# First attention of a four-layer kernel: the order of ScalarE's, TensorE's and GpSimd's work within a step

## Chip, cores, metric

The kernel runs on one NeuronCore of a Trainium2 chip. The metric is the device time of one execution in microseconds, lower is better. Engines are named as in the profile: PE (TensorE matmul; PEld its weight loads), DVE (VectorE), ACT (ScalarE), POOL (GpSimd), SP (SyncE).

## What is computed

Two transformer layers with post-layer-norm, x of 4 x 512 x 512 floats. Only the first attention is touched by the change:

```python
q = (hidden_states @ Wq.T).reshape(B, Sq, H, HD).transpose(0, 2, 1, 3)    # H = 32, HD = 16
k = (hidden_states @ Wk.T).reshape(B, Sq, HKV, HD).transpose(0, 2, 1, 3)  # HKV = 8
...
draft = jnp.einsum('bhqd,bhkd->bhqk', qr, kr)                             # qr, kr: rotated
...
_, draft_indices = jax.lax.top_k(draft, num_remain)                       # num_remain = 128
mask = mask.at[b_idx, h_idx, s_idx, draft_indices].set(0.0)
mask = jnp.where(causal_future[None, None, :, :], neg, mask)
scores = jnp.einsum('bhqd,bhkd->bhqk', qr, kr) / np.sqrt(HD).astype(np.float32) + mask
attn = jax.nn.softmax(scores, axis=-1)
out = jnp.einsum('bhqk,bhkd->bhqd', attn, v)
```

Each query keeps its 128 largest scores among the keys that it may see. A dequantised feed-forward layer, a second attention with a window of 64, and a feed-forward layer with experts follow.

## The kernel before

`attend_layer0` handles 32 pairs of batch and key head, each with 4 query heads, in 16 turns of two pairs. A pair is four units, one for each tile of 128 query rows; a unit's scores are 4 heads x 128 rows x L keys, with L = 128, 256, 384 or 512 (`qt` = 0 to 3). So a turn is eight steps, and I call four steps (one pair) a half-turn. A unit of 128 keys (`qt` = 0) needs no search, as it keeps everything.

Each engine has its own program, an endless list of steps written out by hand: `turns(eng, step)` (L577) calls `step`, and each line `has(stage, ahead)` there runs a stage for the unit that lies `ahead` steps in front of the step's own. The order of these lines is the order in which the engine works; the engines meet only by semaphores, and an engine that waits holds up all that stands behind the wait. A unit n passes through these stages:

- PE `scores` (L623), ahead 6: waits until ACT has finished the exponentials of unit n - 1 (there is one score tile `ps_s`), multiplies, and adds the causal mask.
- DVE `statistics` (L695), ahead 6: row maxima (L700) and, for a searched unit, mean and variance (L703).
- ACT `exponentials` (L913): copies the scores to SBUF (L919) and takes exponentials (L922); both read `ps_s`.
- POOL `first_guess` (L846): from mean and variance a threshold for each row; many small operations, ending in L865.
- DVE `first_count` (L713), ahead 5: how many scores reach the threshold. POOL `move(0)` (L867): moves the threshold.
- ACT `count_scores(1)`, `(2)`, `(3)` (L926), ahead 4, 3, 2: counts again, each followed by POOL `move(1)`, `(2)`, `(3)`, ending in L897.
- DVE `select` (L721), ahead 1: waits for the last move, counts a last time (L709), corrects the choice with the next values, and leaves the kept exponentials (L769).
- PE `sum_unsure` (L672), ahead 1, and DVE `finish` (L798), ahead 0: rows that are unsure are done again (rare); the reciprocal of the row sums (L812) then signals `kept`.
- PE `turn(0)` to `turn(3)` (L638), ACT `probs_out(0)` to `(3)` (L940), PE `attend(0)` to `(3)` (L655): for each block of 128 keys the probabilities are transposed (L650), copied out of PSUM (L947) and multiplied with the values (L666). `turn(0)` waits for `kept`; there are two PSUM banks for the transposes. A unit has as many blocks as `qt` + 1.
- ACT `output` (L950): scales the result (L956), after the unit's last attend.

DVE's step is finish(u), select(u + 1), statistics(u + 6), first_count(u + 5); it is not changed. SP loads queries and keys ahead and is not changed. In words used below, select(1) is the select of a unit with `qt` = 1, step 3 the step whose own unit has `qt` = 3; in step 3 DVE runs finish(3), select(0) (a reciprocal only), statistics(1), and in the next step, 0, select(1), statistics(2), first_count(1).

Of the kernel before, what the change touches and what calls it, by code (L numbers as in the profile page):

```python
# [110 lines left out]
def start_ahead(eng, *groups):  # L111
    for g in groups:
        for s in (g if isinstance(g, list) else [g]):
            eng.sem_inc(s, START)
# [371 lines left out]
def attend_layer0(nc, a, ident, ident16, v_all, qT_dram, kT_dram, o_all):  # L486
# [18 lines left out]
    with ExitStack() as ctx:  # L505
# [94 lines left out]
        @block.sync  # L600
        def _(sp):
            for dst, src in ((mask32, "causal"), (guess, "guess"), (iota, "iota8")):
                sp.dma_start(dst[:], a[src]).then_inc(consts_in, 16)

            def load(i, s):
                for c in range(R0 // 2):
                    sp.dma_start(qT[:, s, c, :].bitcast(F32), qT_dram[bass.ds((i * 2 + c) * P, P), :]).then_inc(heads_in[s], 16)
                sp.dma_start(kT[:, s, :].bitcast(F32), kT_dram[bass.ds(i * P, P), :]).then_inc(heads_in[s], 16)

            load(0, 0)  # L610
            load(1, 1)
            with sp.Fori(1, TURNS) as ii:
                for s in range(2):

                    sp.wait_ge(scored, (ii - 1) * UNITS + (s + 1) * TT)
                    load(ii * 2 + s, s)

        @block.tensor
        def _(pe):
            start_ahead(pe, *attended)  # L620
            pe.wait_ge(consts_ready, 5)

            def scores(ii, u):  # L623
                s, qt = u // TT, u % TT
                n = ii * UNITS + u
                L = (qt + 1) * P
                if qt == 0:
                    pe.wait_ge(heads_in[s], 16 * (R0 // 2 + 1) * (ii + 1))
                pe.wait_ge(exped, after(n))
                for j in range(R0):  # L630
                    rows = slice(j % 2 * (P // 2), (j % 2 + 1) * (P // 2))
                    nc.tensor.matmul(ps_s[:, j, 0:L], qT[rows, s, j // 2, qt * P:(qt + 1) * P],  # L632
                                     kT[rows, s, 0:L], start=True, stop=False)
                for j in range(R0):
                    last = nc.tensor.matmul(ps_s[:, j, L - P:L], ident16[:], mask[:], start=False, stop=True)  # L635
                last.then_inc(scored, 1)

            def turn(kb):  # L638

                def stage(ii, u):  # L640
                    if kb > u % TT:
                        return
                    bank, c = chunk(ii, u, kb)

                    probs = exps[u] if u % TT == 0 else scores_sb[u]
                    if kb == 0:
                        pe.wait_ge(kept, ii * UNITS + u + 1)
                    pe.wait_ge(pT_out[bank], after(c))
                    for j in range(R0):
                        last = nc.tensor.transpose(ps_t[:, bank, j * P:(j + 1) * P],  # L650
                                                   probs[:, j, kb * P:(kb + 1) * P], ident[:])
                    last.then_inc(turned[bank], 1)
                return stage

            def attend(kb):  # L655

                def stage(ii, u):
                    qt, i = u % TT, ii * 2 + u // TT
                    if kb > qt:
                        return  # L660
                    bank, c = chunk(ii, u, kb)
                    if kb == 0:
                        pe.wait_ge(scaled, after(ii * UNITS + u))
                    pe.wait_ge(pT_out[bank], after(c + 1))
                    for j in range(R0):
                        last = nc.tensor.matmul(ps_o[:, j * HD0:(j + 1) * HD0], pT[:, bank, j * P:(j + 1) * P],  # L666
                                                v_all[:, i, kb, :], start=(kb == 0 and j == 0),
                                                stop=(kb == qt), skip_group_check=True)
                    last.then_inc(attended[bank], 1)
                return stage  # L670

            def sum_unsure(ii, u):  # L672
                if u % TT == 0:
                    return
                pe.wait_ge(rated, searched(ii, u) + 1)
                nc.tensor.matmul(ps_f[0:1, 0:R0 + 1], ones[:], unsure[:], start=True, stop=True)\
                    .then_inc(unsure_summed, 1)

            def step(has):
                has(scores, 6)  # L680
                has(turn(0), 0)
                has(turn(1), 0)
                has(attend(0), 0)
                has(turn(2), 0)
                has(attend(1), 0)
                has(turn(3), 0)
                has(attend(2), 0)
                has(attend(3), 0)
                has(sum_unsure, 1)

            turns(pe, step)
# [132 lines left out]
        def _(pool):  # L824
# [73 lines left out]
                return stage  # L898

            def step(has):  # L900
                has(move(3), 2)
                has(move(2), 3)
                has(move(1), 4)
                has(first_guess, 6)
                has(move(0), 5)

            turns(pool, step)
# [1 line left out]
        @block.scalar  # L909
        def _(act):  # L910
            start_ahead(act, exped, pT_out, scaled)

            def exponentials(ii, u):  # L913
                slot, qt, n = u % SLOTS, u % TT, ii * UNITS + u
                L = (qt + 1) * P

                act.wait_ge(stated, n + 1)
                if qt >= 1:
                    nc.scalar.activation(scores_sb[slot][:, :, 0:L], ps_s[:, :, 0:L], ACT.Copy).then_inc(copied, 1)  # L919
                for j in range(R0):  # L920
                    sums = {"accum_out": rsum[:, slot, j:j + 1]} if qt == 0 else {}
                    last = nc.scalar.activation(exps[slot][:, j, 0:L], ps_s[:, j, 0:L], ACT.Exp,  # L922
                                                bias=nmax[:, slot, j:j + 1], **sums)
                last.then_inc(exped, 1)

            def count_scores(c):  # L926
                def stage(ii, u):
                    slot, qt = u % SLOTS, u % TT
                    if qt == 0:
                        return  # L930
                    L = (qt + 1) * P
                    act.wait_ge(moved[c], searched(ii, u) + 1)
                    for j in range(R0):
                        last = nc.scalar.activation(junk_act[:, c - 1, j, 0:L], scores_sb[slot][:, j, 0:L], ACT.Sign,  # L934
                                                    bias=thr[:, slot, j:j + 1], scale=-1.0,
                                                    accum_out=count[:, slot, c, j:j + 1])
                    last.then_inc(counted[c], 1)
                return stage

            def probs_out(kb):  # L940
                def stage(ii, u):
                    if kb > u % TT:
                        return
                    bank, c = chunk(ii, u, kb)
                    act.wait_ge(turned[bank], c + 1)
                    act.wait_ge(attended[bank], after(c))
                    nc.scalar.activation(pT[:, bank, :], ps_t[:, bank, :], ACT.Copy).then_inc(pT_out[bank], 1)  # L947
                return stage

            def output(ii, u):  # L950
                slot, qt, i = u % SLOTS, u % TT, ii * 2 + u // TT
                bank, c = chunk(ii, u, qt)
                act.wait_ge(attended[bank], after(c + 1))
                act.wait_ge(kept, ii * UNITS + u + 1)
                for j in range(R0):
                    last = nc.scalar.activation(o_all[:, i, qt, j * HD0:(j + 1) * HD0],  # L956
                                                ps_o[:, j * HD0:(j + 1) * HD0], ACT.Copy,
                                                scale=rinv[:, slot, j:j + 1])
                last.then_inc(scaled, 1)

            def step(has):
                has(count_scores(3), 2)
                has(probs_out(0), 0)
                has(count_scores(2), 3)
                has(probs_out(1), 0)
                has(count_scores(1), 4)
                has(probs_out(2), 0)
                has(probs_out(3), 0)
                has(exponentials, 6)
                has(output, 0)  # L970

            turns(act, step)
# [970 lines left out]
```

## Time and profile before

| | |
|---|---|
| median of 3 runs | 4011.75 us (4011.46 to 4012.14) |
| profiled execution | 4013.03 us, span 4011.2 us |
| busy over the span | PE 3111.5 us (78%), PEld 2386.2 (59%), DVE 2315.8 (58%), ACT 1841.8 (46%), POOL 1351.3 (34%) |
| busy in 300 to 1800 us, first attention alone | DVE 1292.1, ACT 1148.9, POOL 1045.2, PE 919.3 of 1500 us |
| granted TensorE clock | 0.51 of full in 300 to 1800 us, 0.97 in 2400 to 4011 us |

The shares over the whole span mix stages with different limits: PE is the busiest engine of the later layers, where the first attention's DVE hardly works. A change to the first attention is read from its own stretch, and there from one half-turn, as the stretch repeats itself.

### The profile page before, as it was taken

How to read it: one execution, taken by the hardware profiler on the slowest of the kernel's cores; microseconds unless marked ns; L12 is line 12 of the kernel's file. 1: busy time of each engine (PE TensorE's matmuls, PEld its weight loads, DVE VectorE, ACT ScalarE, POOL GpSimd, SP SyncE). 2: the span in 40 equal slices, each digit the busy share in tenths (PEclk: the TensorE clock that was granted, in tenths of full speed). 3: DMA queues.
4: the chain of work that ended last, by engine and by line, in shares of the span. 5: the costliest groups of instructions: out<-in, count | busy, mean ns of one | idle time of the engine just before them, and what ended most of it. 6: DMA issues, size and time to landing. Idle time of an engine off the chain costs nothing. (4 is left out here: it accounts for less than half of the span.)

```text
span 4011.2 us, 52940 instructions
## 1 busy us (share of the span) xinstructions
PE 3111.5 (78%) x14329; PEld 2386.2 (59%) x14329; DVE 2315.8 (58%) x5976; ACT 1841.8 (46%) x4656; POOL 1351.3 (34%) x4924
## 2 busy tenths in 40 slices
PE   7626666466656666666689999899999999999977
PEld 5425555355555555555444444488888888888843
DVE  3378888888888888888751111233434434334355
ACT  3457787477877777777121000123223223232211
POOL 1157777477777777777000000010101101011000
PEclk9855555555555555555589999999999999999988
DMA  6500000000000000000120000000000000000000
GB/s 172 160 12 17 16 16 16 8 16 16 16 16 16 16 16 14 10 16 1 66 73 1 0 0 0 32 16 26 10 16 26 10 16 17 19 16 11 1 25 29
DMA packets 84847, 98.45 MB, mean 25 GB/s; under 512 B 4932, under 2 KB 62664, under 8 KB 82144
## 3 DMA queue, kind: packets, MB, share of 16 engines
q1 hardware_dynamic: 84708, 97.11, 7.6%
q14 instruction: 115, 0.94, 0.1%
q8 instruction: 24, 0.39, 0.0%
HBM read 67.73 MB, written 29.36 MB: 24 GB/s over the span
## 5 line engine op out<-in xcount | busy, mean ns | idle before, releaser
L934 ACT ACTIVATE a_junk_act<-a_scores,a_thr 128x256 bf16<-128x256 f32 (+2 forms) x1152 | 694.3, 616 | 79.2 <-POOL a_thr L897 79.2
L666 PEld LDWEIGHTS a_ps_o<-v_all,a_pT 128*128 128x128 f32 x2560 | 549.7, 320 | 195.3 <-issue 145.4
L666 PE MATMUL a_ps_o<-v_all,a_pT 128*128 (+1 forms) x2560 | 567.6, 366 | 125.8 <-ACT a_pT L947 124.5
L632 PE MATMUL a_ps_s<-a_kT,a_qT 64*128 64x384 f32 (+3 forms) x512 | 118.9, 562 | 501.6 <-ACT a_exps L922 488.3
L1545 POOL TENSOR_TENSOR a_probs<-a_probs,a_rinv 128x1024 f32<-128x1024 f32 x64 | 121.4, 1898 | 1117.6 <-DVE a_rinv L1571 1117.6
L709 DVE TENSOR_SCALAR_CACHE_REDUCE a_junk<-a_scores,a_thr 128x256 uint8<-128x256 f32 (+2 forms) x768 | 423.1, 605 | 62.3 <-POOL a_thr L897 50.2
L650 PE MATMUL a_ps_t<-ident_sb,a_scores 128*128 128x128 f32 x1152 | 290.5, 425 | 106.2 <-DVE a_rinv L812 100.6
L632 PEld LDWEIGHTS a_ps_s<-a_kT,a_qT 64*128 64x128 f32 x512 | 64.4, 308 | 514.5 <-ACT a_exps L922 491.0
L1368 PE MATMUL a_ps_p<-a_xT_high,a_w_low 128*128 128x512 f32 (+1 forms) x768 | 316.6, 412 | 6.9 <-DVE a_w_low L1556 6.9
L650 PEld LDWEIGHTS a_ps_t<-ident_sb,a_scores 128*128 128x128 f32 x1152 | 240.2, 239 | 115.0 <-DVE a_rinv L812 115.0
L1597 DVE TENSOR_TENSOR x_all<-a_ps_y,x_all 128x512 f32<-128x512 f32 (+1 forms) x128 | 88.5, 691 | 380.1 <-PE a_ps_y L1450 380.1
L1371 PE MATMUL a_ps_p<-a_xT_high,a_w_high 128*128 128x512 f32 (+1 forms) x768 | 301.2, 392 | 0.0
L1369 PE MATMUL a_ps_p<-a_xT_low,a_w_high 128*128 128x512 f32 (+1 forms) x768 | 300.6, 391 | 0.0
L1484 ACT ACTIVATE a_probs<-a_probs 128x1024 f32<-128x1024 f32 x64 | 67.8, 1060 | 497.6 <-DVE a_probs L1564 497.6
L922 ACT ACTIVATE a_exps<-a_ps_s,a_nmax 128x384 f32<-128x384 f32 (+3 forms) x512 | 235.7, 530 | 120.8 <-DVE a_nmax L700 120.8
L947 ACT ACTIVATE a_pT<-a_ps_t 128x512 f32<-128x512 f32 x320 | 182.1, 593 | 150.1 <-PE a_ps_t L650 150.1
L700 DVE TENSOR_REDUCE a_nmax<-a_ps_s 128x4 f32<-128x512 f32 (+3 forms) x128 | 190.2, 1486 | 102.3 <-PE a_ps_s L635 102.2
L1576 DVE TENSOR_TENSOR a_oT_low<-a_ps,a_oT_high 128x512 fp32r<-128x512 f32 x128 | 82.4, 686 | 267.9 <-ACT a_oT_high L1494 267.9
L934 ACT ACTIVATION_READ_ACCUMULATOR a_junk_act<-a_scores,a_thr 128x1 f32 x1152 | 233.2, 202 | 0.0
L769 DVE SCALAR_TENSOR_TENSOR a_scores<-a_exps,a_bound 128x384 f32<-128x384 f32 (+2 forms) x384 | 214.5, 612 | 0.0
L747 DVE SCALAR_TENSOR_TENSOR a_scores<-a_scores,a_thr,a_exps 128x384 f32<-128x384 f32 (+2 forms) x384 | 211.4, 612 | 0.0
L1446 PE MATMUL a_ps_y<-a_wo_high,a_oT_low 128*128 128x512 f32 x512 | 200.0, 391 | 2.5 <-DVE a_oT_low L1576 2.5
(218 smaller groups left out, 6769.8 us busy)
## 6 DMA issues: line engine op xcount, KB each, us to landing
qT_scratch<-p_turned SPq DMA_DIRECT2D x32, 512.0 KB, 3.5
a_qT<-qT_scratch SPq DMA_DIRECT2D x64, 256.0 KB, 2.7
a_loaded<-in_w1T SPq DMA_DIRECT2D x8, 1536.0 KB, 6.3
kT_scratch<-p_turned SPq DMA_DIRECT2D x16, 512.0 KB, 4.7
a_kT<-kT_scratch SPq DMA_DIRECT2D x32, 256.0 KB, 3.5
a_loaded<-in_wo1T SPq DMA_DIRECT2D x8, 1024.0 KB, 4.7
xT_all<-in_qw_gu SPq DMA_DIRECT2D x4, 1376.0 KB, 5.8
p_xT<-in_xT SPq DMA_DIRECT2D x16, 256.0 KB, 2.7
```

What stands on the lines that cost most here:

```text
L650: last = nc.tensor.transpose(ps_t[:, bank, j * P:(j + 1) * P], probs[:, j, kb * P:(kb + 1) * P], ident[:])
L666: last = nc.tensor.matmul(ps_o[:, j * HD0:(j + 1) * HD0], pT[:, bank, j * P:(j + 1) * P], v_all[:, i, kb, :], start=(kb == 0 and j == 0), ...
L700: last = nc.vector.tensor_reduce(nmax[:, slot, :], ps_s[:, :, 0:(qt + 1) * P], AX.X, ALU.max, negate=True)
L709: last = nc.vector.tensor_scalar(junk[:, u % TT if c == 0 else 0, j, 0:L], scores_sb[slot][:, j, 0:L], thr[:, slot, j:j + 1], None, ALU.is ...
L747: last = nc.vector.scalar_tensor_tensor(out=row, in0=row, scalar=thr[:, slot, j:j + 1], in1=exps[slot][:, j, 0:L], op0=ALU.is_lt, op1=ALU. ...
L769: last = nc.vector.scalar_tensor_tensor(out=scores_sb[slot][:, j, 0:L], in0=row, scalar=bound[:, j, 1:2], in1=row, op0=ALU.is_gt, op1=ALU. ...
L922: last = nc.scalar.activation(exps[slot][:, j, 0:L], ps_s[:, j, 0:L], ACT.Exp, bias=nmax[:, slot, j:j + 1], **sums)
L934: last = nc.scalar.activation(junk_act[:, c - 1, j, 0:L], scores_sb[slot][:, j, 0:L], ACT.Sign, bias=thr[:, slot, j:j + 1], scale=-1.0, ac ...
L1368: nc.tensor.matmul(ps_p[:, n % 2, :], w_low[:, k, cols], xT_high[:, k, b, :], start=(k == 0), stop=False)
L1369: nc.tensor.matmul(ps_p[:, n % 2, :], w_high[:, k, cols], xT_low[:, k, b, :], start=False, stop=False)
L1371: last = nc.tensor.matmul(ps_p[:, n % 2, :], w_high[:, k, cols], xT_high[:, k, b, :], start=False, stop=(k == KC - 1))
L1446: nc.tensor.matmul(ps_y[:, t % 2, :], oT_low[:, j, rows], wo_high[:, j, :], start=(j == 0), stop=False)
```

## The change

Three lists of steps are reordered; nothing else.

```diff
@@ PE @@
             def step(has):
-                has(scores, 6)
                 has(turn(0), 0)
                 has(turn(1), 0)
+                has(scores, 6)
                 has(attend(0), 0)
@@ POOL @@
             def step(has):
+                has(first_guess, 5)
                 has(move(3), 2)
                 has(move(2), 3)
                 has(move(1), 4)
-                has(first_guess, 6)
                 has(move(0), 5)
@@ ACT @@
             def step(has):
+                has(exponentials, 5)
+                has(probs_out(0), 0)
+                has(probs_out(1), 0)
                 has(count_scores(3), 2)
-                has(probs_out(0), 0)
+                has(probs_out(2), 0)
                 has(count_scores(2), 3)
-                has(probs_out(1), 0)
+                has(probs_out(3), 0)
                 has(count_scores(1), 4)
-                has(probs_out(2), 0)
-                has(probs_out(3), 0)
-                has(exponentials, 6)
                 has(output, 0)
```

A stage at the head of a step with ahead 5 has the same unit as at the end of the step before with ahead 6. So on ACT the exponentials of a unit now follow the output of the step instead of preceding it, and on POOL the first guess of a unit follows move(0) of the unit before.

ACT, step 3 of a turn, before: from the count of unit 1 (256 wide) to the exponentials of unit 1. The rows L945, L946, L932 and L917 are register and semaphore work of the waits.

```order
L934 ACTIVATE a_junk_act,a_count<-a_scores,a_thr 128x256 x4
L945 REGISTER_ALU
L947 ACTIVATE a_pT<-a_ps_t 128x512
L934 ACTIVATE a_junk_act,a_count<-a_scores,a_thr 128x384 x4
L947 ACTIVATE a_pT<-a_ps_t 128x512
L932 REGISTER_ALU
L934 ACTIVATE a_junk_act,a_count<-a_scores,a_thr 128x512 x4
L945 REGISTER_ALU
L946 REGISTER_ALU
L947 ACTIVATE a_pT<-a_ps_t 128x512 x2
L917 REGISTER_ALU
L919 ACTIVATE a_scores<-a_ps_s 128x1024
```

The same step of the change, from the exponentials of unit 0 at its head to the output's first rows:

```order
L922 ACTIVATE a_exps,a_rsum<-a_ps_s,a_nmax 128x128 x4
L945 REGISTER_ALU
L947 ACTIVATE a_pT<-a_ps_t 128x512 x2
L934 ACTIVATE a_junk_act,a_count<-a_scores,a_thr 128x256 x4
L945 REGISTER_ALU
L946 REGISTER_ALU
L947 ACTIVATE a_pT<-a_ps_t 128x512
L934 ACTIVATE a_junk_act,a_count<-a_scores,a_thr 128x384 x4
L947 ACTIVATE a_pT<-a_ps_t 128x512
L932 REGISTER_ALU
L934 ACTIVATE a_junk_act,a_count<-a_scores,a_thr 128x512 x4
L953 REGISTER_ALU
```

The count of unit 1 has moved from ahead of the first copy of the transposes to behind the second, and the output stands where the exponentials of unit 1 stood.

PE, step 3, before: the scores of unit 1 and then the transposes, attends and transposes of unit 3.

```order
L632 MATMUL a_ps_s<-a_kT,a_qT 128x256 x4
L635 MATMUL a_ps_s<-a_mask,ident_sb 128x128 x4
L647 REGISTER_ALU
L650 MATMUL a_ps_t<-ident_sb,a_scores 128x128 x8
L663 REGISTER_ALU
L664 REGISTER_ALU
L666 MATMUL a_ps_o<-v_all,a_pT 128x16 x4
L650 MATMUL a_ps_t<-ident_sb,a_scores 128x128 x4
```

The same place in the change:

```order
L647 REGISTER_ALU
L650 MATMUL a_ps_t<-ident_sb,a_scores 128x128 x8
L629 REGISTER_ALU
L632 MATMUL a_ps_s<-a_kT,a_qT 128x256 x4
L635 MATMUL a_ps_s<-a_mask,ident_sb 128x128 x4
L663 REGISTER_ALU
L664 REGISTER_ALU
L666 MATMUL a_ps_o<-v_all,a_pT 128x16 x4
L650 MATMUL a_ps_t<-ident_sb,a_scores 128x128 x4
```

The scores of unit 1 now stand between the first eight transposes of unit 3 and its first attend.

## Rows read from the trace of the kernel before

**Rows 1.** Windows: length, then busy PE, PEld, DVE, ACT, POOL; granted clock, DMA.

```profile
300.00:1800.00 1500.00, 919.33 (x4471) 795.60 (x4471) 1292.14 (x4003) 1148.88 (x3419) 1045.24 (x4236) 0.51 0.05 15
...
903.00:918.00 15.00, 13.38 (x60) 11.46 (x60) 10.73 (x39) 13.37 (x42) 11.13 (x48) 0.50 0.00 2
```

**Rows 2.** Waits, 300 to 1800 us: total us, times, longest.

```profile
PE a_ps_s L632 <- ACT a_exps L922: 417.7, 84, 9.2
...
DVE a_nmax L700 <- PE a_ps_s L635: 64.4, 29, 3.8
...
DVE a_junk L709 <- POOL a_thr L897: 43.1, 28, 1.7
```

**Rows 3.** Timeline of DVE, one half-turn: start, length, [idle before <- releaser].

```profile
903.42 0.18 DVE L812 RECIPROCAL a_rinv<-a_rsum 128x4 f32<-128x4 f32 x1 [0.70 <-DVE a_unsure_int L804]
...
903.70 1.22 DVE L700 TENSOR_REDUCE a_nmax<-a_ps_s 128x4 f32<-128x1024 f32 x1
...
907.24 0.48 DVE L709 TENSOR_SCALAR_CACHE_REDUCE a_junk<-a_scores,a_thr 128x256 uint8<-128x256 f32 x1 [1.51 <-POOL a_thr L897]
...
916.74 1.76 DVE L700 TENSOR_REDUCE a_nmax<-a_ps_s 128x4 f32<-128x1536 f32 x1 [2.20 <-PE a_ps_s L635]
...
919.75 0.46 DVE L709 TENSOR_SCALAR_CACHE_REDUCE a_junk<-a_scores,a_thr 128x256 uint8<-128x256 f32 x1
...
922.67 0.61 DVE L709 TENSOR_SCALAR_CACHE_REDUCE a_junk<-a_scores,a_thr 128x384 uint8<-128x384 f32 x1 [0.23 <-issue]
...
955.39 0.18 DVE L812 RECIPROCAL a_rinv<-a_rsum 128x4 f32<-128x4 f32 x1 [0.70 <-DVE a_unsure_int L804]
```

**Rows 4.** Timeline of ACT, step 3 of that half-turn.

```profile
902.02 0.55 ACT L934 ACTIVATE a_junk_act<-a_scores,a_thr 128x256 bf16<-128x256 f32 x1
...
904.81 0.60 ACT L947 ACTIVATE a_pT<-a_ps_t 128x512 f32<-128x512 f32 x1 [0.68 <-PE a_ps_t L650]
...
907.69 0.58 ACT L947 ACTIVATE a_pT<-a_ps_t 128x512 f32<-128x512 f32 x1
...
910.99 1.06 ACT L947 ACTIVATE a_pT<-a_ps_t 128x512 f32<-128x512 f32 x2
911.95 1.02 ACT L919 ACTIVATE a_scores<-a_ps_s 128x1024 f32<-128x1024 f32 x1
...
915.35 0.77 ACT L956 ACTIVATE x_all<-a_ps_o,a_rinv 128x16 f32 x4 [0.94 <-PE a_ps_o L666]
```

**Rows 5.** Timeline of PE, the same step.

```profile
901.57 0.79 PE L632 MATMUL a_ps_s<-a_kT,a_qT 64*128 64x256 f32 x4 [2.88 <-ACT a_exps L922]
...
903.65 1.97 PE L650 MATMUL a_ps_t<-ident_sb,a_scores 128*128 128x128 f32 x8 [0.74 <-DVE a_rinv L812]
905.46 1.89 PE L666 MATMUL a_ps_o<-v_all,a_pT 128*128 x8
907.18 1.09 PE L650 MATMUL a_ps_t<-ident_sb,a_scores 128*128 128x128 f32 x4
...
911.63 3.60 PE L666 MATMUL a_ps_o<-v_all,a_pT 128*128 x16 [0.48 <-ACT a_pT L947]
915.15 1.01 PE L632 MATMUL a_ps_s<-a_kT,a_qT 64*128 64x384 f32 x4
```

**Rows 6.** Timeline of POOL: first rows of move(3), move(1), first_guess and the next move(3).

```profile
904.39 0.19 POOL L886 TENSOR_SCALAR a_error<-a_count 128x4 f32<-128x4 f32 x1 [0.73 <-ACT a_junk_act L934]
...
911.42 0.19 POOL L886 TENSOR_SCALAR a_error<-a_count 128x4 f32<-128x4 f32 x1
...
915.08 0.20 POOL L855 TENSOR_TENSOR a_tmp<-a_stats 128x4 f32<-128x4 f32 x1
...
919.06 0.19 POOL L886 TENSOR_SCALAR a_error<-a_count 128x4 f32<-128x4 f32 x1 [0.42 <-ACT a_junk_act L934]
```

**Rows 7.** Transposes in this attention and in the second: count, busy us, mean ns.

```profile
L650 PE MATMUL a_ps_t<-ident_sb,a_scores 128*128 128x128 f32 x1152 | 290.5, 425 | 106.2 <-DVE a_rinv L812 100.6
...
L1398 PE MATMUL a_ps<-ident_sb,a_probs 128*128 128x128 f32 x512 | 68.9, 279 | 16.2 <-POOL a_probs L1545 16.2
```

## The prediction

> **What bounds the kernel now.** I read the profile by windows first. Only the first attention is edited; in its steady part, 300 to 1,800 us, DVE is busy 1,292 of 1,500 us, ACT 1,149, PE 919 at a granted clock of 0.51, POOL 1,045 [rows 1]. The reader should see that DVE is nearest to full, so the next question is what DVE waits for. The list of waits answers it: in the same stretch two of DVE's waits come once in each half-turn (four steps, one head): the maxima of a 384-wide unit on PE's scores, 64.4 us in 29, and the count of a 256-wide unit on POOL's threshold, 43.1 us in 28. PE's own waits for ACT's exponentials are far larger, 417.7 us in 84 [rows 2], but they cost nothing unless DVE ends up waiting.
>
> Last I read the timeline of one half-turn, engine by engine. I number steps by u mod 4 and units alike, so unit 1 is a 256-wide one. The reciprocals that end finish(3) stand at 903.42 and 955.39: a half-turn is 51.97 us [rows 3]. DVE is released late twice in it: 1.51 us before select(1) at 907.24, and 2.20 us before statistics(2) at 916.74 [rows 3]. Everything else on DVE is work or the short ends of finish. So 3.71 us is all that the half-turn could lose with DVE's work unchanged, and the two waits are where the change must be costed. Both stand between finish(3) and statistics(2).
>
> The first wait's chain starts on ACT: count_scores(3) of unit 1 begins at 902.02, before the probabilities of step 3 [rows 4]; POOL's move(3) begins at 904.39 [rows 6]; DVE's select(1) at 907.24. From the start of that count to select(1) it is 5.22 us. The second wait's chain is: finish(3), PE's transposes at 903.65, ACT's four copies and two counts, the exponentials of unit 1 from 911.95 to 914.41 (0.94 us idle before 915.35) [rows 4], PE's scores(2) at 915.15 [rows 5], statistics(2) at 916.74.
>
> **The change, part by part.** No instruction is added, removed or resized; DVE's order and SP's are untouched. Everything is worked out from the same finish(3), 903.42.
>
> *ACT, count_scores(3) behind two copies.* In step 3 the count of unit 1 used to stand ahead of probs_out(0); now it stands behind probs_out(0) and probs_out(1), and those need the transposes of unit 3, which need finish(3). The first copy cannot start before 904.81 as now. The second has to wait for the other four transposes: eight take 1.97 us, four 1.09 [rows 5], so it starts about 0.9 us later, at 905.7, and the count at 906.2 (a copy takes about 0.5 of ACT's time: two of them end at 911.95 after starting at 910.99 [rows 4]). By the same 5.22 us, select(1) then starts at 911.4 instead of 907.24. The 1.51 us wait grows by 4.2.
>
> *PE, scores behind turn(0) and turn(1).* In step 3 this puts scores(1) behind finish(3) too. The transposes still start at 903.65; scores(1) at 905.46, where the attend stood [rows 5]. The 384-wide scores take 1.59 us from 915.15 to DVE's start at 916.74; the 256-wide one has 0.79 us of matmuls against 1.01, so about 1.4. DVE's statistics(1) starts at 906.85 instead of 903.70 and ends near 908.9. Alone this would cost 1.6 us; here it is covered, because select(1) cannot start before 911.4. On PE scores(1) delays what is queued behind it by 1.2 us (1.4 less the 0.16 by which 905.46 lies before the end of 903.65 plus 1.97). Attend(0) goes to 906.65, turn(2), 1.72 behind it, to 908.4, and the third copy of ACT, which follows the start of its transposes by 1.16 as the first does (904.81 less 903.65), to 909.5.
>
> *ACT, output ahead of the exponentials.* From the third copy on ACT has: copy and count of unit 2, 2.88 us (904.81 to 907.69), copy and count of unit 3, 3.30 (907.69 to 910.99) [rows 4], ending at 915.7; then output(3), 0.77, which used to come after the exponentials. It needs the last attend: by the present spacing that starts some 3.5 us behind turn(2) (911.63 less 907.18, without the waits) and ends 3.60 later, at 915.5, just in time. The exponentials of unit 1 take 2.46 and end at 918.9, and PE and the start of DVE add 0.06 and 1.59: statistics(2) starts at 920.5 instead of 916.74, **3.8 us later**. The other condition is earlier: select(1) from 911.4, and 7.30 us long (907.24 to 914.54), ends at 918.7. So the later one sets it.
>
> *POOL, first_guess ahead of the moves, one step later.* In step order it is an exchange with move(0) alone. Unit 1's first guess stood directly behind move(1) of unit 3 already, as unit 0 has no move(0), and still does. That move starts after the count that ends at 915.8, so near 916.1; move and gap are 3.66 (911.42 to 915.08), the guess 3.56 (to 0.42 before 919.06) [rows 6]. The guess ends near 923.3; the first count that reads it was at 919.75 and is now wanted at 923.55. Covered, by 0.25 us. Select(2), at 922.67 before and 926.5 now, needs the move behind it, 2.85 long by the first one: 926.1. Covered, by 0.4. If that cover fails, the excess is paid in every half-turn.
>
> *What gains.* Exponentials no longer hold the transposes back in steps 1 and 2, and ACT is free of output earlier. DVE has no wait there (the only two are above), so I count that at nothing: the engine that would be released is not the late one, and DVE's 38.65 us from statistics(2) at 916.74 to the next finish(3) at 955.39 run on with no wait but finish's own.
>
> **Sum.** Per half-turn 3.8 us, all in waits of DVE. Statistics(2) follows a finish(3) for u from 4 to 120 in fours: 30 times. The 31st has no statistics left; its loss lies between 0 and 4.2, taken as 0. 30 times 3.8 is 114. The profiled execution took 4,013.03 us, its span 4,011.2; it becomes 4,127. The median of the runs, 4,011.75, lies 1.3 lower: 4,126. About 0.2%, 8 us, is what a measurement of this kernel can tell from no change. For the range: if overlap hides ACT's longer chain, only select(1) is left: 7.3 behind 911.4 is 2.0 us a half-turn, 60 in all, 4,072.
>
> **Rivals.**
> - *Only the select(1) path counts* (the chain of copies is shorter than I add up, say because the transposes slip ahead): 4,072. For it: 1.8 us between the two conditions. Against it: ACT is in one piece from 904.81 to 914.41 now. Chance 0.10.
> - *POOL falls behind.* Its move beside select(1) takes 3.66 where the one beside statistics takes 2.85 (904.39 to 907.24), a factor 1.28. If first_guess and the next move stretch so, that is 1.0 and 0.8, less the 0.4 of cover: 1.4 more, 42 in all, 4,168. It decides from the point where first_guess falls beside select(1) instead of statistics(2). Chance 0.09. The Trainium skill (GPSIMD Engine Reference, Specifications) says GpSimd shares its SBUF interfaces with VectorE and contends with instructions that have two SBUF inputs; the longer move beside select's two-input passes agrees [rows 6], and by that rule first_guess, beside statistics that read PSUM, keeps 3.56 us and the sum stays at 114.
> - *The clock rises.* In the new step 3 PE runs unbroken from 903.65 to about 915.5. At the full clock a transpose takes 279 ns (mean) against 425 here [rows 7], a third less; of 7.4 us of PE work in the chain (1.81, 1.2, 1.72, 1.09, 1.59) 2.5 would go, and 1.4 a half-turn would be left by the select(1) path: 42, 4,054. Against it: in 903 to 918 PE was busy 13.38 of 15 us and the granted clock stayed at 0.50 [rows 1], the 1.2 GHz level. Chance 0.04. The Trainium skill (TensorE: Matmul & The Clock Gate, Part 1) says the throttled level is the default and activity releases it; in that row it did not.
> - *The waits change places.* The one before select(1) grows by 2.2 and the one before statistics(2) goes: 4,012. It needs the count of unit 1 to start at 904.2, before the copies in front of it can. Chance 0.03.
> - *Faster.* Exponentials at the head of a step give PE its scores earlier, statistics(2) and select(1) find everything ready, both waits go: 3.7 times 30, 111 less, 3,901. For it: PE's 417.7 us of waiting for exponentials [rows 2]. It decides if the count of unit 1 starts before 900.5 (5.22 ahead of the end of statistics(1), 907.24 less 1.51), 2.9 us before finish(3), for which it now queues. Chance 0.03.
>
> **The numbers.** The forecast itself has 0.71. The range runs from 4,070, which takes in the first rival, to 4,165, a further 1.3 us a half-turn on the forecast and most of the way to POOL's case; it leaves out same, faster, clock and part of POOL. Faster by over 0.2% 0.03, within 0.2% 0.03, slower 0.94.
>
> **What would show it.** Right: a half-turn of 55.8 us between the reciprocals of finish(3); before select(1) DVE waits for POOL's threshold about 2.5 us; a new wait of statistics(1) for PE's scores, 3.1 us; that of statistics(2) near 1.8; the three 7.4 instead of 3.7. Busy times as before, granted clock near 0.5. Statistics(1) on time, or a count of unit 1 that starts ahead of the copies, would show the first two steps wrong; a statistics(2) that follows select(1) at once, the third; a DVE wait before first_count(1) or select(2), the fourth. Wrong altogether if DVE's waits stay at 3.7 us or shrink.

## The result, and the profile after

The changed kernel takes 4164.02 us (median of 4 runs, 4161.03 to 4166.2), the kernel before 4011.94 (median of 4): a ratio of 1.0375 (95% interval 1.0357 to 1.0393), so slower, as forecast, but by 152 us and not 114: just inside the range and close to its upper end. The profiled execution took 4165.69 us, with a span of 4163.9.

Windows of the changed kernel (length, busy PE, PEld, DVE, ACT, POOL, granted clock, DMA); the second one is the stretch behind a finish(3), as the second window in [rows 1], but in another half-turn:

```profile
300.00:1800.00 1500.00, 795.59 (x4066) 706.65 (x4065) 1182.78 (x3657) 1057.57 (x3115) 944.91 (x3873) 0.51 0.04 14
1014.20:1029.20 15.00, 12.41 (x60) 11.46 (x60) 8.82 (x35) 11.58 (x36) 7.50 (x35) 0.50 0.00 1
```

All engines are less busy in the same 1500 us, so nobody got more work; there is more waiting. Waits of the changed kernel in that stretch (total us, times, longest):

```profile
DVE a_nmax L700 <- PE a_ps_s L635: 124.9, 52, 3.2
DVE a_junk L709 <- POOL a_thr L897: 65.6, 45, 2.4
DVE a_junk L709 <- POOL a_thr L865: 36.4, 12, 3.4
POOL a_tmp L855 <- issue: 34.6, 13, 2.9
```

The first two stood in [rows 2] with 64.4 and 43.1 us. The third and fourth are new: DVE's first count waits for POOL's first guess, and POOL's first guess itself starts late with nothing that the profile can name as its releaser. The timeline of DVE shows one row out of an earlier half-turn, which is discussed below, and then two half-turns of both kinds, as [rows 3] showed one before:

```profile
979.04 0.48 DVE L709 TENSOR_SCALAR_CACHE_REDUCE a_junk<-a_scores,a_thr 128x256 uint8<-128x256 f32 x1 [2.90 <-POOL a_thr L865]
...
1014.63 0.18 DVE L812 RECIPROCAL a_rinv<-a_rsum 128x4 f32<-128x4 f32 x1 [0.70 <-DVE a_unsure_int L804]
1018.14 1.23 DVE L700 TENSOR_REDUCE a_nmax<-a_ps_s 128x4 f32<-128x1024 f32 x1 [3.23 <-PE a_ps_s L635]
1022.54 0.48 DVE L709 TENSOR_SCALAR_CACHE_REDUCE a_junk<-a_scores,a_thr 128x256 uint8<-128x256 f32 x1 [2.38 <-POOL a_thr L897]
1031.71 1.76 DVE L700 TENSOR_REDUCE a_nmax<-a_ps_s 128x4 f32<-128x1536 f32 x1 [1.81 <-PE a_ps_s L635]
...
1070.17 0.18 DVE L812 RECIPROCAL a_rinv<-a_rsum 128x4 f32<-128x4 f32 x1 [0.70 <-DVE a_unsure_int L804]
...
1087.24 1.76 DVE L700 TENSOR_REDUCE a_nmax<-a_ps_s 128x4 f32<-128x1536 f32 x1 [1.87 <-PE a_ps_s L635]
1093.72 0.48 DVE L709 TENSOR_SCALAR_CACHE_REDUCE a_junk<-a_scores,a_thr 128x256 uint8<-128x256 f32 x1 [3.39 <-POOL a_thr L865]
```

The half-turn from 1014.63 to 1070.17 is 55.54 us long and has the three waits that were forecast: 3.23, 2.38 and 1.81, in all 7.42. The one behind it has them too, and 3.39 us more before first_count(1): such half-turns take 58.7.

ACT and PE in the half-turn from 1014.63, as [rows 4, 5]:

```profile
1016.87 0.60 ACT L947 ACTIVATE a_pT<-a_ps_t 128x512 f32<-128x512 f32 x1 [0.26 <-PE a_ps_t L650]
1017.37 0.50 ACT L934 ACTIVATE a_junk_act<-a_scores,a_thr 128x256 bf16<-128x256 f32 x1
...
1020.78 0.60 ACT L947 ACTIVATE a_pT<-a_ps_t 128x512 f32<-128x512 f32 x1 [1.35 <-PE a_ps_t L650]
...
1026.96 0.73 ACT L956 ACTIVATE x_all<-a_ps_o,a_rinv 128x16 f32 x4
```

```profile
1016.77 0.79 PE L632 MATMUL a_ps_s<-a_kT,a_qT 64*128 64x256 f32 x4
...
1019.57 1.09 PE L650 MATMUL a_ps_t<-ident_sb,a_scores 128*128 128x128 f32 x4
...
1030.12 1.01 PE L632 MATMUL a_ps_s<-a_kT,a_qT 64*128 64x384 f32 x4 [2.84 <-ACT a_exps L922]
```

This finish(3) stands 111.21 us later than the one the forecast counted from. Second copy, count of unit 1, third copy, output, scores(1), turn(2): each lies within 0.1 us of its forecast time plus 111.21.

POOL, as [rows 6]: the first guess of unit 1 in the half-turn from 1014.63 and in the one behind it.

```profile
1030.88 0.20 POOL L855 TENSOR_TENSOR a_tmp<-a_stats 128x4 f32<-128x4 f32 x1
1034.24 0.20 POOL L865 TENSOR_TENSOR a_thr<-a_tmp 128x4 f32<-128x4 f32 x1
...
1086.36 0.20 POOL L897 TENSOR_TENSOR a_thr<-a_thr,a_tmp 128x4 f32<-128x4 f32 x1
1089.45 0.20 POOL L855 TENSOR_TENSOR a_tmp<-a_stats 128x4 f32<-128x4 f32 x1 [2.90 <-issue]
...
1093.40 0.20 POOL L865 TENSOR_TENSOR a_thr<-a_tmp 128x4 f32<-128x4 f32 x1
```

In the first the guess follows the move at once and takes 3.56 us, as forecast. In the second, 2.90 us pass between the end of the move and the guess. What lies there is the end of the loop. A turn is one pass of a loop, eight steps, so every second half-turn holds POOL's jump back. The instructions at the loop's line (L594) on POOL's sequencer, in the kernel before and then in the changed one (shortest, median and longest duration in ns, then first and last start in us):

```profile
L594 POOLq COMPARE_BRANCH  x1: 45/45/45, 918.5 to 918.5; - x1
L594 POOLq FUSED_REGOPS  x1: 50/50/50, 918.7 to 918.7; - x1
```

```profile
L594 POOLq COMPARE_BRANCH  x1: 45/45/45, 1086.4 to 1086.4; - x1
L594 POOLq FUSED_REGOPS  x1: 59/59/59, 1089.1 to 1089.1; - x1
```

From the branch to the first instruction at the loop's head it took 0.3 us before and takes 2.7 now (2.5 to 2.7 over the 14 jumps).

The branch at 918.5 stands in the very half-turn that the forecast counted from, 903.42 to 955.39: behind the first guess of unit 1 and in the 0.42 us ahead of move(3) at 919.06, which [rows 6] put down to ACT. In the changed kernel the same half-turn runs from 955.98 to 1014.63 and is 58.65 us long. Its three waits are 3.23, 2.37 and 1.82 us, and first_count(1) at 979.04 waits 2.90 more, as the guess is now behind the branch.

The page's table of DMA queues has one more trace of it, instruction packets, before and then changed:

```profile
q14 instruction: 115, 0.94, 0.1%
```

```profile
q14 instruction: 185, 1.52, 0.1%
```

70 more packets are five for each of 14 jumps back. (Attend_layer0 has 16 turns; one lies outside the loop, and 15 passes have 14 jumps.) In the trace two packets start within 4 us of each of these branches in the changed kernel, and none in the kernel before. So the theory that the experiments had to test: the sum of the forecast was right in its ACT, PE and output terms, some 3.7 us a half-turn or 112 us for 30, and what it lacks, some 40 us, is POOL's jump, which now stands ahead of the guess and fetches instructions.

### The profile page after: what moved, and what is told of

Read it like the earlier page. It is cut to its first block and busy times, and to the rows that moved or that the text cites. A ratio compares the mean times of both kernels' runs of the same rounds, so it can differ in the third digit from the quotient of the medians.

```text
span 4163.9 us, 52940 instructions
## 1 busy us (share of the span) xinstructions
PE 3073.2 (74%) x14329; PEld 2372.3 (57%) x14329; DVE 2317.8 (56%) x5976; ACT 1852.1 (44%) x4656; POOL 1338.7 (32%) x4924
## 5 line engine op out<-in xcount | busy, mean ns | idle before, releaser
L666 PE MATMUL a_ps_o<-v_all,a_pT 128*128 (+1 forms) x2560 | 538.6, 356 | 11.4 <-ACT a_pT L947 11.4
L947 ACT ACTIVATE a_pT<-a_ps_t 128x512 f32<-128x512 f32 x320 | 191.3, 609 | 380.8 <-PE a_ps_t L650 380.8
L919 ACT ACTIVATE a_scores<-a_ps_s 128x1024 f32<-128x1024 f32 (+2 forms) x96 | 140.5, 1464 | 160.6 <-DVE a_stats L703 160.6
```

## Experiments

**POOL's part undone.** The changed kernel with POOL's list of before.

```diff
             def step(has):
-                has(first_guess, 5)
                 has(move(3), 2)
                 has(move(2), 3)
                 has(move(1), 4)
+                has(first_guess, 6)
                 has(move(0), 5)
```

> The changed kernel with POOL's list as it was before (first_guess at ahead 6, behind move(1)). Theory A: ACT's and PE's new order costs 3.7 us in each of 30 half-turns, and POOL's new order about 3 us more in 14 of them, because the first guess of unit 1 is then the first work behind the jump back to the loop's head, where POOL stands 2.9 us with nothing to wait for. So the wait of the first count for L865 goes and every half-turn is 55.5 us: 4,122 us. Rival B: the guess is late because POOL's operations are stretched by DVE's beside them; the order of POOL's list matters little, and the time stays within 10 us of 4,164.

4113.71 us, ratio to the kernel before 1.0254 (1.0237 to 1.0271): 50 less than with the whole change. No first count waits for a guess, and there are 115 instruction packets again. So POOL's part is where the unforeseen time comes from. Some 14 of the 50 us are not POOL's, but TensorE's clock, which rose in more half-turns here (below, with the clock rival). In half-turns across the jump select(2) now waits up to 0.53 us for its move, which the forecast had covered by 0.4.

**POOL's loop cut elsewhere.** The changed kernel; only where POOL's loop begins and ends is moved, from between two turns to between steps 1 and 2. The order of its work is the same.

```diff
-            turns(pool, step)
+            def turns_cut(eng, step, cut):
...
+                for u in range(-AHEAD, cut):
+                    run(0, u, False)
+                with eng.Fori(0, TURNS - 1) as ii:
+                    for u in range(cut, UNITS):
+                        run(ii, u, False)
+                    for u in range(cut):
+                        run(ii + 1, u, False)
+                for u in range(cut, UNITS):
+                    run(TURNS - 1, u, True)
+
+            turns_cut(pool, step, 2)
```

> The changed kernel with the same order of POOL's work, but its loop over turns cut between steps 1 and 2 instead of between steps 7 and 0, so that the jump back no longer stands ahead of the first guess of unit 1. Theory A (the jump back costs, wherever no work covers it): the wait of the first count for L865 goes, 55.5 us in each half-turn, 4,122 us; the idle time without a releaser is found ahead of the first guess of unit 3, where the first count is 8 us away. Rival C (the second pair of a turn is slower for another reason, its data or its slots): every second half-turn stays at 58.7, 4,164 us.

4122.54 us, 1.0274 (1.0257 to 1.0292). The jump still costs the same, and 185 packets are still fetched, but it now stands ahead of the guess of unit 3, where there is slack:

```profile
1093.80 0.20 POOL L855 TENSOR_TENSOR a_tmp<-a_stats 128x4 f32<-128x4 f32 x1 [2.69 <-issue]
```

DVE's waits for a guess are gone, and half-turns take 55.6 and 55.8 us where the clock is low. So what costs is not the order of first_guess and the moves, but the jump ahead of a guess without slack.

**POOL's program lengthened.** The changed kernel, order and loop as they are, with 16 one-column memsets ahead of the loop. With first_guess at the head of a step, one guess fewer is run ahead of the loop, so POOL's loop lies 13 instructions earlier in its program than in the kernel before, counted by the records of the trace. The memsets put it 3 later than there.

```diff
+        pad = m.sbuf("pad", [P, 16])
...
             t.memset(ones[:], 1.0).then_inc(consts_ready, 1)
+            for n in range(16):
+                t.memset(pad[:, n:n + 1], 0.0)
```

> The changed kernel, all three lists as changed, with 16 one-column memsets of a tile of their own on POOL ahead of its loop, so that the loop lies 16 instructions later in POOL's program, a few behind where it lay in the kernel before. Theory P (where the loop lies decides whether its jump back fetches instructions): the jump takes 0.25 us again, the instruction packets fall from 185 to 115, the wait for L865 goes: 4,118 us. Theory O (the order of the list decides: what is queued ahead of the jump covers it or not): nothing changes, 4,164 us.

4120.42 us, 1.0265 (1.0247 to 1.0283), 44 less for 16 instructions more; some 9 of them are again the clock. 116 packets; the jump takes 0.25 us, half-turns across it 56.1 instead of 58.7, and the wait for the guess is nearly gone:

```profile
DVE a_junk L710 <- POOL a_thr L868: 3.4, 10, 0.4
```

This separates the two accounts of POOL: the order of the lists is that of the change here, and the first guess of unit 1 takes 3.58 us across the jump. The 4.14 us that it took there in the changed kernel hold one pause of 0.66 us between two operations, and none of them is longer. So it was not the contention by which my rival priced its case. The cover of 0.25 us is a near thing even so: in ten half-turns it is short, by 0.4 us at most. Why a loop 13 instructions earlier makes the jump fetch and one 3 later does not, these runs don't show. The Trainium skill (Runtime: NRT & Kernel Launch, Instruction fetch mechanics) says that a jump to a target outside the pages at hand forces a DMA fetch before execution goes on; the packets agree.

**POOL's part alone**, in the kernel before.

> The kernel before with POOL's list alone changed. POOL's program is then that of the changed kernel, so its jump back to the loop's head should again take about 2.7 us (branch to first instruction at the head) instead of 0.25, ahead of the first guess of unit 1. The first count that reads the guess had 1.1 us to spare, so in every second half-turn DVE waits about 1.6 us for L865: 15 x 1.6 = 24: 4,038 us, half-turns 51.9 and 53.5 in turn. Rival: the 2.7 us show only where PE and ACT are late as well: 4,014.

4047.25 us, 1.0079 (1.0062 to 1.0096). A cost of 32 us with ACT's and PE's order untouched, again in every second half-turn and with 185 packets: the waits for the guess are 31.4 us in 14, or 2.2 each and not the 1.6 expected, so the run lies 9 us above the 4,038.

**ACT's part alone.** The kernel before with ACT's list of the change.

> The kernel before with ACT's list alone changed. Theory A: the count of unit 1 queues behind two copies, select(1) starts 4.2 us later (its wait 5.7 instead of 1.5), and the exponentials behind count, copy, output reach PE 2.4 us later, as the scores of unit 1 no longer delay the third copy: half-turns of 54.3 us, 30 x 2.4 = 72: 4,084 us. Rival: only the output ahead of the exponentials costs, 0.8 a half-turn: 4,036.

4126.67 us, 1.028 (1.0263 to 1.0298): neither. The wait before select(1) is near the one expected, but there is one more, before select(2): mostly 1.35 to 1.42 us in each half-turn, 41 of the 43 us by which the run lies above 4,084. DVE:

```profile
1008.94 0.48 DVE L709 TENSOR_SCALAR_CACHE_REDUCE a_junk<-a_scores,a_thr 128x256 uint8<-128x256 f32 x1 [5.60 <-POOL a_thr L897]
1016.93 1.76 DVE L700 TENSOR_REDUCE a_nmax<-a_ps_s 128x4 f32<-128x1536 f32 x1 [0.63 <-PE a_ps_s L635]
...
1023.91 0.61 DVE L709 TENSOR_SCALAR_CACHE_REDUCE a_junk<-a_scores,a_thr 128x384 uint8<-128x384 f32 x1 [1.35 <-POOL a_thr L897]
```

and, of the same kernel, ACT's copy and PE's rows ahead of it:

```profile
1017.79 0.60 ACT L947 ACTIVATE a_pT<-a_ps_t 128x512 f32<-128x512 f32 x1 [2.49 <-PE a_ps_t L650]
```

```profile
1015.35 1.01 PE L632 MATMUL a_ps_s<-a_kT,a_qT 64*128 64x384 f32 x4 [3.77 <-ACT a_exps L922]
...
1016.69 1.06 PE L650 MATMUL a_ps_t<-ident_sb,a_exps 128*128 128x128 f32 x4
```

The last count of unit 2 stands behind probs_out(0) of unit 0 on ACT; those transposes stand behind scores(2) on PE, and scores(2) wait for the late exponentials. PE's part of the change, transposes ahead of scores, takes just this wait away. That is why both together (the first experiment, 4113.71) cost less than ACT's alone.

**PE's part alone.**

> The kernel before with PE's list alone changed. Theory A: statistics(1) starts about 3.2 us later, ends 3.2 later and pushes select(1) back by 1.6, but statistics(2) waited 2.2 us for PE anyway, and ACT's chain to it is not touched: the three waits become 3.2, 0 and 0.6, their sum stays 3.7, the time within 8 us of 4,012. Rival, as the prediction put it: alone it costs 1.6 us a half-turn, 48 in all: 4,060.

4041.76 us, 1.0068 (1.0051 to 1.0085): between the two. My prediction said that scores behind the transposes would cost 1.6 us alone. They cost 0.9 a half-turn (52.65 and 52.9 instead of 51.8 and 51.96). DVE:

```profile
1023.86 1.23 DVE L700 TENSOR_REDUCE a_nmax<-a_ps_s 128x4 f32<-128x1024 f32 x1 [3.23 <-PE a_ps_s L635]
1027.17 0.48 DVE L709 TENSOR_SCALAR_CACHE_REDUCE a_junk<-a_scores,a_thr 128x256 uint8<-128x256 f32 x1 [1.28 <-issue]
...
1087.49 1.76 DVE L700 TENSOR_REDUCE a_nmax<-a_ps_s 128x4 f32<-128x1536 f32 x1 [1.51 <-PE a_ps_s L635]
```

Statistics(1) waits 3.23 us, which takes the 1.51 before select(1) away and eats into the 2.20 before statistics(2). Two things remain. In one half-turn of a turn, DVE's own jump back, 2.7 to 3.1 us in every kernel here, had lain beside the wait of 1.51; now 1.28 us of it are bare. In the other, statistics(2) still waits 1.51.

**A version for the waits of before.** If DVE's two waits of 3.71 us are what a half-turn can lose, lists of their own for each of the four steps should be able to remove them. The kernel before with such lists (of PE, ACT and POOL; ACT's shown):

```diff
+            def step(has, q):
+                if q == 0:
+                    has(probs_out(0), 0)
+                    has(exponentials, 6)
+                    has(output, 0)
+                    has(count_scores(2), 3)
...
+                else:
+                    has(probs_out(0), 0)
+                    has(count_scores(2), 3)
+                    has(probs_out(1), 0)
+                    has(exponentials, 6)
+                    has(probs_out(2), 0)
+                    has(probs_out(3), 0)
+                    has(count_scores(3), 3)
+                    has(count_scores(1), 4)
+                    has(output, 0)
```

> The kernel before with lists that differ by u mod 4, so that each late stage goes ahead of what kept it: the last count of units 1 and 2 and its move one step earlier, the exponentials of unit 1 ahead of the third copy, the scores of unit 2 ahead of the last two attends of unit 3, the first guesses of units 1 and 2 ahead of the moves. Theory: DVE's two waits of 1.5 and 2.2 us were all that could be had; both go, but 1.3 us of DVE's own jump back to its loop's head shows in every second half-turn: 48.3 and 49.6 us, 30 x 3.0 = 90 less: 3,922 us. Rival: ACT, now with 41 of 48 us busy, or POOL becomes late elsewhere, new waits of DVE take the place of the old ones: 4,012 or more.

4067.63 us, 1.013 (1.0113 to 1.0147): the rival. The two waits went, and new ones came, the first with 97.6 us in 27:

```profile
DVE a_unsure_int L807 <- issue: 97.6, 27, 4.5
DVE a_nmax L703 <- PE a_ps_s L635: 30.6, 12, 3.1
```

It is finish(1), which waits for sum_unsure(1) on PE; that stood behind an attend of unit 0, and this behind ACT's copy. The second row is statistics(1) in every second half-turn. The packets are 185 in this kernel too, and I took that wait for a consequence of POOL's jump, some 35 us ahead of it; no run tested that by itself.

The same kernel with DVE's loop cut between steps 1 and 2, to hide DVE's jump.

> As e7, with DVE's loop cut between steps 1 and 2, so that its jump back stands behind a first count of 2.2 us instead of statistics(1). Theory: the 1.3 us in every second half-turn shrink to 0.5 or less: 12 us or more below e7. Rival: the jump is as bare there: the same as e7.

4074.19 us, 1.0142 (1.0125 to 1.0159): missed. The wait of finish(1) grew to 122.1 us in 27; as long as that wait ends last, a jump moved elsewhere frees nothing.

Next, sum_unsure(1) ahead of attend(0) of unit 0, and in step 2 output and exponentials ahead of the third count (PE's part shown):

```diff
+                if q == 0:
+                    has(sum_unsure, 1)
                 has(attend(0), 0)
...
-                has(sum_unsure, 1)
+                if q != 0:
+                    has(sum_unsure, 1)
```

> e7 with two lines moved: in step 0 PE's sum_unsure(1) ahead of attend(0), and in step 2 ACT's output and exponentials ahead of the third count of unit 1. In e7 finish(1) waited 2.63 and 4.52 us alternately for sum_unsure(1), 97.6 us over the attention. Theory (that wait is a queueing behind attend(0) on PE and nothing else): it goes, and the time falls by 80 to 100 us from e7's 4,068 to 3,970 to 3,990; the wait of statistics(1) in every second half-turn, about 3 us, stays. Rival (it is given back, the chain of counts being the tighter one): DVE waits instead before another select, 4,050 to 4,070.

4030.07 us, 1.0038 (1.0024 to 1.0052). The wait of finish(1) is gone, as the theory said; but only 38 of its 98 us were gained, as the counts are now late before three selects (131.3 us in 83, up to 3.1). Both theories had a part. The wait of statistics(1), expected to stay, is gone too; select(3) waits 3.0 us in the half-turns across POOL's jump and 1.5 in the others.

With 244 memsets at the start of POOL's program, so that its loop lies 258 instructions behind its place in the kernel before (it lay 14 behind in the last three versions):

> e9 with 244 one-column memsets of a tile of their own on POOL at the start of the program, where POOL waits over 20 us for its first input, so that POOL's loop of the first attention lies 244 instructions later. Theory (where the loop lies decides whether POOL's jump back takes 0.3 or 2.6 us): about 115 instruction packets instead of 185, no jump of over 2 us, the 3 us wait of statistics(1) goes in every second half-turn, some 40 us below e9. Rival (another placement, same cost): 185 packets and the time of e9 within 8 us.

4008.78 us, 0.9984 (0.9975 to 0.9993). 117 packets: the placement is confirmed once more, on other lists. It gave 21 us and not 40: what the jump cost in the version ahead of it was the 1.5 us more before select(3), 14 times, and three waits of 1.0 to 1.5 us before the selects remained. Last, three exchanges in the order of moves and counts (POOL's steps 0 and 3, then ACT's step 1):

```diff
                 if q == 0:
                     has(first_guess, 6)
-                    has(move(0), 5)
                     has(move(2), 3)
+                    has(move(0), 5)
...
                 else:
-                    has(first_guess, 6)
                     has(move(2), 3)
+                    has(first_guess, 6)
                     has(move(3), 3)
...
-                    has(count_scores(1), 4)
                     has(count_scores(3), 2)
+                    has(count_scores(1), 4)
```

> e10 with three exchanges: on POOL move(2) ahead of move(0) in step 0 and ahead of first_guess in step 3, on ACT the third count of unit 3 ahead of the first of unit 1 in step 1. In e10 DVE still waits before select(1), select(2) and select(3), 1.5, 1.0 and 1.5 us, 114 us in all; before two of them POOL's last move had itself waited 2.8 and 3.2 us for ACT's last count, and that count for a move(2) that stood behind a first_guess or a move(0) although its own count was done. Theory (the order of the moves is what is late): the waits before select(2) and select(3) go and the one before select(1) shrinks; 60 to 110 us below e10, 3,900 to 3,950. Rival (POOL's moves beside select are stretched and a first guess is late instead): a wait before a first_count, within 20 us of e10.

3952.59 us, 0.9848 (0.9835 to 0.9862): 1.5% faster than the kernel before. It is 56 us below the version ahead of it, a little short of the 60 to 110 expected. DVE in this kernel:

```profile
1031.03 0.48 DVE L718 TENSOR_SCALAR_CACHE_REDUCE a_junk<-a_scores,a_thr 128x256 uint8<-128x256 f32 x1 [1.11 <-POOL a_thr L906]
...
1044.07 0.61 DVE L718 TENSOR_SCALAR_CACHE_REDUCE a_junk<-a_scores,a_thr 128x384 uint8<-128x384 f32 x1 [0.15 <-issue]
...
1061.11 0.75 DVE L718 TENSOR_SCALAR_CACHE_REDUCE a_junk<-a_scores,a_thr 128x512 uint8<-128x512 f32 x1 [0.15 <-issue]
```

The waits before select(2) and select(3) are gone, the one before select(1) is 1.11 us here and up to 1.6 in the other half-turns, and half-turns take 49.1 and some 50.4 us.

## Why the prediction was right, and where it was not

*ACT's count behind two copies, PE's scores behind the transposes, output ahead of the exponentials:* right, on their own rows. The three waits were forecast as 3.1, 2.5 and 1.8 and measured as 3.23, 2.38 and 1.81; the sum of 7.4 is 7.42. Half-turns without POOL's jump take 55.5 us where the same ones took 51.8 before, so the term of 3.8 a half-turn measured 3.7: 112 us for 30, against 114.

*POOL's first guess, "covered, by 0.25 us":* the step that failed. The forecast had the first guess of unit 1 directly behind move(1) of unit 3, "and still does". That holds in half-turns without the jump back. It fails in every second one, and the forecast's own is one of these: in it a turn ends, and POOL's branch lies between the end of one step 3 and the head of the next step 0. The change moves first_guess from the one to the other, and so across the branch. The jump stood behind the guess and took 0.3 us; now it stands ahead of it and takes 2.5 to 2.7. The guess then starts up to 2.9 us late and takes some 0.6 us longer, and first_count(1) waits 2.90 and 3.39 us in the two rows shown, the sign that the prediction itself named for this step. Against the same half-turns before, with 51.96 us, those with the jump are some 6.9 longer, 3.1 of it beyond the term of 3.7: 44 us over the 14 jumps. 112 and 44, less 6 that the clock gave back and plus 3 at the end (both below), are 153, and 152.7 us lie between the two profiled executions. The rival "POOL falls behind" named the place, and its 4,168 lies near the result, but by another mechanism: its contention would have cost 1.4 us in each half-turn, and the runs show 3.1 in every second one, gone when the loop is moved.

That the time lies inside the range is in part luck: the range ended at 4,165 to leave room for most of that contention, 39 us, and the jump that nobody had priced cost about as much.

*"It decides from the point where first_guess falls beside select(1)":* wrong; it decides from which side of POOL's branch first_guess stands on, and from where the loop lies in POOL's program.

*"Alone this would cost 1.6 us"* (PE's scores): 0.9, as the wait behind it absorbs a part.

*The clock rival:* it came true in a few half-turns. In two stretches of the same place in the changed kernel the granted clock was not the same:

```profile
352.00:367.50 15.50, 10.95 (x70) 9.46 (x69) 9.44 (x37) 14.26 (x43) 8.00 (x38) 0.61 0.01 2
410.00:425.50 15.50, 12.66 (x64) 11.27 (x63) 9.24 (x36) 13.71 (x41) 8.37 (x39) 0.50 0.00 1
```

In six of the 30 half-turns such a window shows 0.61. Five of these were 0.6 to 1.2 us shorter than their like (54.5 instead of 55.5, or 57.5 and 58.1 instead of 58.7). The sixth holds the second look at unsure rows (88.0 us before, 93.45 now) and lost 5.5 us where its like lost some 6.9. The clock of the whole stretch stayed at 0.51, near the 1.2 GHz level. What becomes shorter is the wait of statistics(2), as in one half-turn of the kernel with POOL's part undone:

```profile
994.70:1010.20 15.50, 10.94 (x71) 9.45 (x69) 9.48 (x37) 14.31 (x43) 9.04 (x43) 0.61 0.00 1
```

```profile
1009.98 1.76 DVE L700 TENSOR_REDUCE a_nmax<-a_ps_s 128x4 f32<-128x1536 f32 x1 [0.69 <-PE a_ps_s L635]
```

There the wait is 0.69 us instead of 1.8. In that kernel 16 of the 30 half-turns show 0.61 in the window, with the loop cut elsewhere 8, and with the program lengthened 12, each 0.9 to 1.5 us shorter than its like; in the kernel before no window does. Together that is some 20, 10 and 15 us against 6 in the changed kernel. So of the 50, 41 and 44 us by which these runs lie below it, some 14, 4 and 9 are the clock, and 35 to 37 are the jump. Why the clock rises in one half-turn and not in the next, these runs don't show.

*The 31st half-turn,* taken as 0 between 0 and 4.2: 3.0 us are lost behind the last reciprocal of a select(0) (152.7 in all, less 149.3 between the first such reciprocal and the last, less 0.4 ahead of the first).

*What gains,* counted at nothing: nothing was seen in this change. But PE's part gives back the wait that ACT's alone has before select(2). The parts alone cost 112, 27 and 32 us, 171 in all, together 152: parts that lie in one chain of waits can't be added.

## What to carry to other kernels

Where a step is covered by a few tenths of a microsecond, look at all its repetitions, and above all at the one that lies across the end of a loop. Moving a stage from the end of a step to the head of the next looks like no change in order, but in the body's last step it carries the stage across the jump back. When a change alters how many instructions stand ahead of a loop, look at the instruction packets and at the time from the branch to the loop's head; a few idle instructions can be cheaper than the fetch. And remove waits of the bounding engine by working backwards through who released them, one at a time: each removal showed the next queueing, and only the fifth version beat the kernel before by more than a measurement can tell from no change.

## What the runs showed of the hardware

Where POOL's loop lies decides what its jump back costs. By the records of the traces, with the loop at its place in the kernel before, or 3 or 258 instructions later (the lengthened program; the padded versions by quarters), it took 0.2 to 0.3 us from the branch to the loop's head and the kernel fetched 115 to 117 instruction packets. With the loop 13 earlier (the change, and POOL's part alone) or 14 or 79 later (the versions by quarters without padding; the loop cut elsewhere) it took 2.5 to 2.9 us and 185 packets were fetched, five of about 8 KB for each jump. The body has 375 or 376 records in all of them. DVE's jump takes 2.7 to 3.1 us in every kernel here. Where the bounds between cheap and dear places lie was not tried.
